# Loading order, LayerNorm statistics and output stores of a quantized-FFN / retention kernel rearranged

## The diff under test

Four things are rearranged; the arithmetic of x stays the same.

- The bias and identity loads are issued ahead of the x loads, on semaphores of their own, and the fence behind the opening loads becomes a wait of VectorE for the bias and one of TensorE for the identity.
- `ln_stats` is split into `ln_chunk` (two ScalarE passes over one row chunk) and `ln_tail` (the small VectorE steps, the square root and now the negated mean). In the first FFN, two chunks are recorded in each of the 8 blocks of the weight quantizer, behind the block's cast, and the tail behind the last block. In the second LayerNorm and the second FFN all 16 chunks and the tail stay together.
- Waits of VectorE, TensorE and GpSimd for the "ld" loads stand ahead of the loop over x.
- In the second FFN each row chunk (512 KB) is stored right after VectorE has finished it, and the fence and the four stores of 2 MB at the end go.

```diff
--- before.py
+++ after.py
@@ -189,31 +189,35 @@
         wq_src_done = []
         wq_tr_done = []
         wo_ev = []
+        c.op("sync", "dma_start", out=bias_half,
+             in_=bias_dr.partition_broadcast(128)).inc("wa", 16)
+        c.op("sync", "dma_start", out=id_sb, in_=id_dr).inc("wb", 16)
+        x_ld = []
         for i in range(4):
             c.op("sync", "dma_start", out=x_sb[:, 4 * i:4 * i + 4, :],
                  in_=x_in[:, 4 * i:4 * i + 4, :]).inc("ld", 16)
-        c.op("sync", "dma_start", out=bias_half,
-             in_=bias_dr.partition_broadcast(128)).inc("ld", 16)
+            x_ld.append(c.cnt["ld"])
         c.op("sync", "dma_start", out=m128_sb, in_=m128_dr).inc("ld", 16)
-        c.op("sync", "dma_start", out=id_sb, in_=id_dr).inc("ld", 16)
         c.op("vector", "memset", ones_row, 1.0).inc("v")
-        c.wait("vector", "ld")
+        c.wait("vector", "wa", 16)
         c.vsync(c.op("vector", "tensor_copy", bias_hi, bias_half))
         c.vsync(c.op("vector", "tensor_tensor", ffntmp, bias_half, bias_hi,
                      ALU.subtract))
         c.op("vector", "tensor_copy", bias_lo, ffntmp).inc("v")
-        c.fence()
-
-        def ln_stats(src3d, eps):
-            for rc in range(RC):
-                if rc >= 1:
-                    c.wait("scalar", "s")
-                c.op("scalar", "activation", sqscr, src3d[:, rc, :],
-                     AF.Identity,
-                     accum_out=ln_sum[:, rc:rc + 1]).inc("s")
-                c.wait("scalar", "s")
-                c.op("scalar", "activation", sqscr, src3d[:, rc, :], AF.Square,
-                     accum_out=ln_sq[:, rc:rc + 1]).inc("s")
+        c.wait("tensor", "wb", 16)
+
+        def ln_chunk(src3d, rc, gate_ld=None):
+            if gate_ld is not None:
+                c.wait("scalar", "ld", gate_ld)
+            c.wait("scalar", "s")
+            c.op("scalar", "activation", sqscr, src3d[:, rc, :],
+                 AF.Identity,
+                 accum_out=ln_sum[:, rc:rc + 1]).inc("s")
+            c.wait("scalar", "s")
+            c.op("scalar", "activation", sqscr, src3d[:, rc, :], AF.Square,
+                 accum_out=ln_sq[:, rc:rc + 1]).inc("s")
+
+        def ln_tail(eps):
             c.wait("vector", "s")
             c.wait("vector", "v")
             c.vsync(c.op("vector", "tensor_scalar", ln_mean, ln_sum, 1.0 / D,
@@ -230,6 +234,8 @@
             c.wait("scalar", "v")
             c.op("scalar", "activation", ln_rstd, ln_tsc, AF.Sqrt).inc("s")
             c.wait("vector", "s")
+            c.op("vector", "tensor_scalar", negm_sb[:, 0:16], ln_mean, -1.0,
+                 None, ALU.mult).inc("v")
 
         b32 = lambda ap: ap.rearrange("p (a b) -> p a b", b=32)
 
@@ -324,11 +330,11 @@
                 c.op("scalar", "copy", dst_fn(kc), pt[:]).inc("s")
             return c.cnt["s"]
 
-        def ffn_sublayer(build_wdt):
-            ln_stats(x_sb, EPS_LN)
-            c.op("vector", "tensor_scalar", negm_sb[:, 0:16], ln_mean, -1.0,
-                 None, ALU.mult).inc("v")
-            negm_v = c.cnt["v"]
+        def ffn_sublayer(build_wdt, emit_out=False):
+            if not build_wdt:
+                for rc in range(RC):
+                    ln_chunk(x_sb, rc)
+                ln_tail(EPS_LN)
 
             global qby_y, rb_buf, cm_buf
             if build_wdt:
@@ -373,12 +379,15 @@
                         w_B2(jc - 1)
                     wtq[jc] = q_B1(jc % 2, wyy[jc])
                     wcast[jc] = q_cast(jc % 2, wtq[jc])
+                    ln_chunk(x_sb, 2 * jc, x_ld[-1] + 16)
+                    ln_chunk(x_sb, 2 * jc + 1, x_ld[-1] + 16)
                     if jc + 2 < KC:
                         w_dma(jc + 2)
                     if jc >= 1:
                         w_tr(jc - 1)
                 w_B2(KC - 1)
                 w_tr(KC - 1)
+                ln_tail(EPS_LN)
                 c.wait("gpsimd", "s")
                 c.op("gpsimd", "dma_start", out=wdt_dr, in_=wdt_flat).inc("g", 16)
                 w_end_v = c.cnt["v"]
@@ -445,7 +454,15 @@
                 c.op("vector", "scalar_tensor_tensor", x_sb[:, rc, :], fp,
                      0.5, x_sb[:, rc, :], ALU.mult, ALU.add).inc("v")
                 ev_done[rc] = c.cnt["v"]
-
+                if emit_out:
+                    c.wait("gpsimd", "v", ev_done[rc])
+                    c.op("gpsimd", "dma_start", out=out_v[:, rc, :],
+                         in_=x_sb[:, rc, :]).inc("g", 16)
+
+            c.wait("vector", "ld")
+            c.wait("tensor", "ld")
+            c.wait("gpsimd", "ld")
+            negm_v = c.cnt["v"]
             x_d(0, max(negm_v, w_end_v))
             x_d(1, max(negm_v, w_end_v))
             for rc in range(RC):
@@ -809,12 +828,7 @@
             c.wait("gpsimd", "g")
             return
 
-        ffn_sublayer(build_wdt=False)
-        c.fence()
-
-        for i in range(4):
-            c.op("gpsimd", "dma_start", out=out_v[:, 4 * i:4 * i + 4, :],
-                 in_=x_sb[:, 4 * i:4 * i + 4, :]).inc("g", 16)
+        ffn_sublayer(build_wdt=False, emit_out=True)
         c.wait("gpsimd", "g")
 
     with nc.Block() as block:
```

## The program it belongs to

```python
def _layernorm(x, axis=-1, eps=1e-5):
    m = jnp.mean(x, axis=axis, keepdims=True)
    v = jnp.var(x, axis=axis, keepdims=True)
    return (x - m) / jnp.sqrt(v + eps)

def ffn(x, weight, bias):            # weight (1024, 1024), bias (1024,)
    xq, xs = _mx_quantize(x2)        # blocks of 32: scale = max|block| / 7.5,
    wq, ws = _mx_quantize(w2)        # values to the nearest FP6 (E2M3) number
    xd = (xq * xs[..., None]).reshape(x2.shape)
    wd = (wq * ws[..., None]).reshape(w2.shape)
    return xd @ wd.T + bias

# x: (8, 2048, 1024) float32; retention: 8 heads of 128, decay mask,
# per-head normalisation, gate silu(X @ W_G), projection W_O
x = x + 0.5 * ffn(_layernorm(x), weight, bias)
x = x + retention(_layernorm(x), Wq, Wk, Wv, W_G, W_O)
x = x + 0.5 * ffn(_layernorm(x), weight, bias)
```

## The kernel as it stood

| | before |
|---|---|
| time, median of 3 | 1879.51 us (1878.92 to 1885.4) |
| the profiled execution, its own time | 1878.18 us |
| its span on the slowest core, core 0 | 1876.6 us |
| busy: VectorE (DVE) | 1015.6 us, 54% |
| busy: TensorE matmul (PE) | 836.8 us, 45% |
| busy: ScalarE (ACT) | 539.5 us, 29% |
| mean granted TensorE clock, cores | 0.731 to 0.735 |

### Profiler output for the unedited kernel

How to read it: one execution, slowest core, us unless ns; L and a number is a source line. 1 busy time by engine, 2 the same in 40 slices (tenths; PEclk the granted TensorE clock), 3 DMA queues, 4 the chain that set the end, 5 groups by cost and what they waited for, 6 DMA issues and landing times.

```text
span 1876.6 us, 15544 instructions; the slowest of 8 cores (1871.9 to 1876.6 us)
## 1 busy us (share of the span) xinstructions
PE 836.8 (45%) x3904; PEld 358.8 (19%) x3904; DVE 1015.6 (54%) x1496; ACT 539.5 (29%) x1414; POOL 20.8 (1%) x41
## 2 busy tenths in 40 slices
PE   0001135445460657759685445555419114454443
PEld 0000011111110223324243223233204001111110
DVE  0299798888860223330115555555523078888880
ACT  2612222222218600003234444444410722222220
POOL 0000000000000100000000000000001000000000
PEclk9999986666655568879896677776759656666656
DMA  7010100000000454440200000000034100000004
GB/s 214 12 33 23 45 0 1 0 1 0 1 1 14 166 180 141 173 148 9 67 1 1 1 1 1 1 1 1 1 112 134 68 0 0 0 1 0 0 1 179
DMA packets 18853, 81.28 MB, mean 43 GB/s; under 512 B 2000, under 2 KB 2000, under 8 KB 16464
## 3 DMA queue, kind: packets, MB, share of 16 engines
q1 hardware_dynamic: 11904, 53.02, 8.6%
q0 software_dynamic: 6864, 27.27, 4.2%
HBM read 61.41 MB, written 18.87 MB: 43 GB/s over the span
## 4 chain that ended last, share of the span: by engine, by line
PE 41%; DVE 24%; ACT 14%; issue 12%; DMA 6%; SPq 1%; DVEq 1%; ACTq 0%; POOL 0%; POOLq 0%
PE psc L60 33%; DVE arena L60 24%; ACT arena L60 14%; PE pbig L60 4%; PE pt L60 4%; DMA arena<-wo 1%; DMA arena<-wq 1%; DMA arena<-wk 1%; DMA arena<-wv 1%; DMA arena<-ident 1%; SPq L60 1%; DVEq L68 1%; DMA arena<-wg 1%; ACTq L68 0%; POOL out L60 0%
## 5 line engine op out<-in xcount | busy, mean ns | idle before, releaser
L60 PE MATMUL psc<-arena 128*128 128x512 bf16 (+1 forms) x2240 | 651.3, 444 | 137.0 <-DVE arena L60 116.7
L60 PE MATMUL pt<-arena 128*128 128x128 bf16 x576 | 137.0, 263 | 869.1 <-ACT arena L60 435.0
L60 PEld LDWEIGHTS psc<-arena 128*128 128x128 bf16 (+1 forms) x2240 | 226.7, 107 | 486.6 <-issue 329.8
L60 DVE TENSOR_SCALAR arena<-arena 128x1024 f32<-128x1024 f32 (+4 forms) x347 | 169.1, 507 | 240.0 <-ACT arena L60 188.0
L60 DVE TENSOR_TENSOR arena<-arena 128x1024 f32<-128x1024 f32 (+3 forms) x316 | 247.7, 784 | 33.3 <-DVE arena L60 0.5
L60 DVE SCALAR_TENSOR_TENSOR arena<-arena 128x1024 f32<-128x1024 int32 (+3 forms) x211 | 240.4, 1139 | 29.0 <-ACT arena L60 7.9
L60 PEld LDWEIGHTS pt<-arena 128*128 128x128 bf16 x576 | 60.0, 104 | 957.0 <-issue 948.2
L60 ACT ACTIVATE arena<-arena 128x1024 f32<-128x1024 f32 (+2 forms) x187 | 184.2, 986 | 152.7 <-DVE arena L60 144.2
L60 ACT CAST arena<-arena 128x1024 int32<-128x1024 f32 x40 | 41.8, 1045 | 534.4 <-DVE arena L60 534.4
L60 ACT COPY arena<-pt 128x128 bf16<-128x128 bf16 x576 | 138.4, 265 | 183.2 <-PE pt L60 182.2
L60 ACT CAST arena<-psc 128x512 bf16<-128x512 f32 (+1 forms) x224 | 105.9, 495 | 293.0 <-DMA arena<-wg 188.8
(11 more groups left out here) (14 smaller groups left out, 105.5 us busy)
## 6 DMA issues: line engine op xcount, KB each, us to landing
arena<-x SPq DMA_DIRECT2D x4, 2048.0 KB, 19.6
xspill<-arena POOLq DMA_DIRECT2D x16, 512.0 KB, 2.9
arena<-qsc SPq DMA_DIRECT2D x8, 1024.0 KB, 4.8
arena<-ksc SPq DMA_DIRECT2D x8, 1024.0 KB, 4.9
arena<-xspill POOLq DMA_DIRECT2D x16, 512.0 KB, 4.5
out<-arena POOLq DMA_DIRECT2D x4, 2048.0 KB, 16.2
arena<-wf SPq DMA_DIRECT2D x8, 512.0 KB, 4.2
arena<-wq SPq DMA_DIRECT2D x8, 512.0 KB, 4.4
```

What stands on the lines that cost most here:

```text
L60: inst = getattr(getattr(self.nc, eng), name)(*a, **k)
```

## On the chip

The edit saved 3.2% of the run time.

| | before | after |
|---|---|---|
| time, median | 1878.95 us | 1819.19 us |
| ratio, 95% interval | | 0.9677 (0.9666 to 0.9688) |
| span of the profiled execution | 1876.6 us (core 0) | 1817.7 us (core 6) |
| mean granted TensorE clock, cores | 0.731 to 0.735 | 0.727 to 0.736 |
| busy VectorE / TensorE matmul / ScalarE | 1015.6 / 836.8 / 539.5 us | 1015.5 / 840.1 / 539.6 us |

What follows compares the result with a forecast made beforehand. The prediction took two stretches, at the start and the end, to stand alone on the path, with the matmul stages between unchanged. From 1879.5 us it took 41 for the start and 22 for the end: 1816 us, range 1808 to 1827.

Steps and rivals of the forecast that it cites:

- the start: Opening of the kernel, where ScalarE's 41.14 us of statistics stand alone on the path: the change gives 41 us.
- the end: After 1848.09 only stores remain: 28.5 us shrink to one 512 KB store, 2.9 us, plus 3 us closing; 22 us less.
- The start of the quantizer: Weight quantizer needs only its first 512 KB of weight, queued behind x: begins at 35.5 instead of 78.59, 43 us earlier.
- The statistics in the blocks: In the quantizer's 8 blocks, 10.4 us of ScalarE work fits VectorE's 12.65 us, with an estimated 2 us to spare.
- The tail: Small steps from 76.42 to 78.59 come back behind the last quantizer block, waiting for the copies: 2.2 us.
- The way it could have gone slower: Statistics and store descriptors delay VectorE about 3 us in each of 24 iterations or more, clock falls: 1890 us; slower 0.01.
- The fear that the bias load would keep its 7 us of issue time ahead of x: Opening loads: if the bias load's 7 us of issue stays ahead of x, the start gives 34 us, time about 1824.

## Review

### Why the prediction was right

**The outcome and its cause.** The time fell from 1878.95 to 1819.19 us because two stretches in which VectorE and TensorE had nothing to do became short: the start by 39.0 us and the end by 21.6 us in the traces. At the start, 41 us of LayerNorm statistics on ScalarE moved into the blocks of the weight quantizer, where ScalarE had time. At the end, 15 of 16 output stores moved beside the second FFN loop. With the statistics put back in front of the quantizer the kernel took 1855.18 us, 35.8 us more. With all stores put back at the end it took 1841.31 us, 21.9 us more. With the opening loads and their fence put back it took 1823.90 us, 4.5 us more. The three together are 62 us, where 60 us were gained; the difference is within the intervals.

**The start of the quantizer.** The prediction put it 43 us earlier, at 35.5, since the first weight load would be queued behind x. It starts at 34.86, 43.7 us earlier. With the early loads but the statistics still in front, VectorE began at 34.32 and then waited 37.29 us for ScalarE. So the load was a condition and the order on ScalarE was the gain. The estimate missed by 0.7 us only, to the good side.

**The statistics in the blocks.** The prediction counted 10.4 us of ScalarE work in a block against 12.65 us of VectorE's own work, and so expected a fit with 2 us to spare. ScalarE's side was right: from the start of the cast to the end of the square it took 10.3 us (64.55 to 74.89), and 10.0 in a later block. VectorE's side was measured to the wrong step. It ran from the reduction at 106.39 to the step at 119.04, but the instruction that takes the square is the pair of comparisons ahead of it, in the trace before:

```profile
117.65 1.29 DVE L60 TENSOR_SCALAR arena<-arena 128x1024 f32<-128x1024 f32 x2
```

That is 11.3 us behind the reduction, and the cast starts 0.17 us behind the reduction, so 11.1 us were there for ScalarE's 10.0 to 10.3. The work fits by 0.7 to 1.1 us and not by 2: the conclusion held, on a thinner margin than the prediction had reason to think. The blocks run at the same length with and without the statistics in them (140.86 and 140.89 us from the first square to the tail). With four chunks a block, VectorE waited 3.9 us in each of three blocks and 0.9 us in the first, and the kernel took 1833.28 us. Four more passes of 1.24 us each are 5.0 us, of which 3.9 showed, so the slack really is that small.

**The tail.** 2.2 us were expected to come back behind the last block. From the quantizer's last step to the first reduction over x it now takes 7.2 us instead of 4.5, 2.7 us more. The small steps are as long as before; but ScalarE's first pass for the loop over x, which used to follow the last copy at once, now stands behind the tail, at 183.91.

**What was missing.** The 41.14 us of statistics held ScalarE's table load of 1.28 us. The prediction let it vanish with them, but something has to load the table, and it now stands ahead of the first square: VectorE waits 2.54 us there instead of 1.25. Another 0.8 us of the quantizer's length (143.1 against 141.0 us) went to two gaps of 0.5 us on VectorE. They are there with the statistics in front too, so hiding the statistics doesn't cause them; the runs don't show what does. So the start gave 43.7 us less 2.1 and 2.7, which is 39.0 us (the first reduction over x starts at 185.16 instead of 224.12), where 41 were forecast.

**The end.** 22 us were forecast: 28.5 us from the issue of the stores to the end should shrink to one 512 KB store of 2.9 us and 3 us to close the program, a figure that stood in none of the rows. From the last store's issue to the end it now takes 7.3 us (1810.41 to 1817.7). The last store landed after 2.9 us, as assumed, but to close the program took 4.4 us and not 3. A part that the sum didn't have gave 0.4 us back: without the fence the issue follows the last addition after 0.56 us instead of 0.98. Counted from the last addition, 29.5 us became 7.85, which is 21.6 us. The median of the 16 stores, from issue to landing, is 3.1 us. The Trainium skill ("DMA: Bandwidth & Descriptors", section "Anatomy of one DMA — SWDGE (gpsimd) path") fits such a transfer as 2.0 us plus the bytes over 436 GB/s; by that page's figures 512 KB would be an estimated 3.2 us, and the stores' 3.1 us agrees.

**The way it could have gone slower.** The prediction named delays to VectorE of 3 us or more in each block and chunk, from statistics and from the stores' descriptor work, and a lower clock, with 1890 us. None of it showed. The second FFN loop took 340.3 us with the early stores and 340.2 us with the stores at the end, at a granted clock of 0.61 both times. The fear that the bias load would keep its 7 us of issue time ahead of x was unfounded too: issued first it takes 0.37 us. The long issue passed to the mask load behind x, 6.37 us, where nothing waited for it.

The forecast of 1816 us is 3 us under the time. The start explains 2 us of it (39.0 us where 41 were forecast: the table load's 1.3, the gaps' 0.8 and the tail's 0.5 us, less the 0.7 us by which the quantizer began earlier), and the end 0.4 us. The rest can't be told from the difference between cores.

### What to carry to other kernels

Look first for stretches in which one engine or the DMA queue works alone: what they hold can be moved beside a stage that another engine bounds, and the gain is at most the length of the stretch: at the start 43.7 us went and 4.8 us came back behind it. Whether it fits there is read within one block of that stage, from the moment the helping engine can begin to the instruction that takes its next result, and not from its busy share: four chunks in a block cost 12.5 us of waiting where two cost nothing, at the same total. Make sure which instruction takes the result: one step too far made 2 us of slack out of 0.7 to 1.1. When work is taken off the front of an engine's list, look at what stood with it, such as a table load, for the next instruction inherits it.

One step was left untried. VectorE still waits 26.84 us at the start for 512 KB of weight that are queued behind 8 MB of x. The bias load, of the same size, landed after 4.0 us when it came first. Whether the quantizer would begin earlier, and the kernel be faster, with the first weight loads ahead of x too, no run shows; the statistics would still have to wait for x.

### What the runs showed of the hardware

- In this kernel a load on SyncE was held in its issue when 8 MB of x were queued ahead of it. The bias load took 7.34 us to issue and 25.0 us to land behind x, and 0.37 us and 4.0 us when it came first. The hold then passed to the 32 KB mask load: 6.37 us to issue directly behind x, against 1.23 us when the bias load stood between them.
- ScalarE's table load was executed where ScalarE's first activation stands, behind the wait of that activation (38.24 in the kernel after, 43.09 with the loads put back), and not in the idle time from the program's start. When the statistics stood first, it ran at 32.97 and VectorE's first reduction started independently of it.
- Stores to HBM issued from GpSimd during the FFN loop, 0.76 us of GpSimd time each, slowed neither VectorE nor TensorE measurably: 340.3 us for the loop with them, against 340.2 us without.
- Storing 8.39 MB at the end took 29.2 us in four pieces and 30.9 us in sixteen, counted from the last addition to the end of the span. The rate in the middle of it was mostly 340 to 400 GB/s, with single slices of 0.8 us from 302 to 425.
